# A decoder layer in float32r: two unused SBUF buffers shift the tiles that TensorE reads

## The diff under test

Two buffers that nothing reads or writes are allocated: 96 float32 (384 bytes of each partition) behind x_res, and 24 float32 (96 bytes) behind m_cols. Every tile allocated behind them moves up by 384 bytes, and by 480 from V_odd on. The stated layout is that the tiles that TensorE reads begin at multiples of 256 or 512 bytes of a partition. No instruction, size or order changes.

```diff
         x_res = sb("x_res", [P, BATCH * KT, DIM], F32)
+        sb("space", [P, 96], F32)
         xTH = sb("xTH", [P, KT, SEQ], F32R)
         xTL = sb("xTL", [P, KT, SEQ], F32R)
         raw = sb("raw", [P, CHUNK], F32)
...
         m_cols = sb("m_cols", [P, KT, STACK + HPG], F32)
 
+        sb("more_space", [P, 24], F32)
         V_odd = sb("V_odd", [P, KT, DIM], F32)
         oTH_more = sb("oTH_more", [P, SEQ], F32R)
         oTL_more = sb("oTL_more", [P, SEQ], F32R)
```

## What the kernel has to compute

```python
x = x + attn(layernorm(x))                 # 16 heads of 32, biases on q, k, v, o
x = x + cross(layernorm(x), ctx_512)       # causal, keys and values from the first 512 rows of a 128-wide context
h = gelu(layernorm(x) @ proj1.T + b1)      # 512 -> 2048
x = x + h @ proj2.T + b2                   # 2048 -> 512
```

## Baseline

| | before |
|---|---|
| measured time, median of 3 | 1122.56 us |
| span of the profiled execution | 1120.8 us |
| TensorE matmuls, busy | 1090.9 us, 97% |
| TensorE weight loads, busy | 762.6 us, 68% |
| VectorE, ScalarE, GpSimd busy | 677.5, 477.5, 455.8 us |
| granted TensorE clock | 0.999 |
| DMA | 110.29 MB, mean 98 GB/s |

### One profiled run, no edit

How to read it: one execution, slowest core, us unless ns; L and a number is a source line. 1 busy time by engine, 2 the same in 40 slices (tenths; PEclk the granted TensorE clock), 3 DMA queues, 4 the chain that set the end, 5 groups by cost and what they waited for, 6 DMA issues and landing times.

```text
span 1120.8 us, 15755 instructions
## 1 busy us (share of the span) xinstructions
PE 1090.9 (97%) x5712; PEld 762.6 (68%) x5712; DVE 677.5 (60%) x1303; ACT 477.5 (43%) x792; POOL 455.8 (41%) x416
## 2 busy tenths in 40 slices
PE   6899999999999999999999999999999999999998
PEld 5656666666666655665666666658878887887886
DVE  6677776677667778778787797844543224324222
ACT  6364464556545756645555556551221112111110
POOL 1257444444556766656546586862010001001000
PEclk9999999999999999999999999999999999999999
DMA  8833442333334446445445446303201001001001
GB/s 278 268 107 114 121 129 76 101 107 95 108 106 140 122 133 174 121 129 163 153 124 177 123 142 188 86 1 102 96 1 38 1 1 37 0 0 38 1 1 38
DMA packets 73736, 110.29 MB, mean 98 GB/s; under 512 B 6976, under 2 KB 45888, under 8 KB 71744
## 3 DMA queue, kind: packets, MB, share of 16 engines
q1 hardware_dynamic: 70864, 102.00, 30.3%
q0 software_dynamic: 2080, 6.82, 2.1%
q10 hardware_dynamic: 720, 0.54, 0.1%
HBM read 71.58 MB, written 37.75 MB: 98 GB/s over the span
## 4 chain that ended last, share of the span: by engine, by line
PE 86%; POOL 5%; ACT 3%; DVE 2%; issue 2%; DMA 1%; SPq 0%; DVEq 0%; ACTq 0%; POOLq 0%
PE PS L1091 18%; PE PS L1092 18%; PE PS L1093 18%; PE PS L1230 11%; PE PS L1214 9%; PE PS L1197 9%; POOL P_sum L868 3%; PE PS L1217 1%; ACT PT L1009 1%; PE PS L1225 1%; PE PS L1121 1%; ACT stackQ L991 1%; POOL P_sum L874 1%; POOL oTL L857 1%; DMA stackK<-scratch 1%
## 5 line engine op out<-in xcount | busy, mean ns | idle before, releaser
L1009 ACT ACTIVATE PT<-PS 128x512 f32<-128x512 f32 (+1 forms) x432 | 229.0, 590 | 152.5 <-PE PS L1214 65.9
L868 POOL TENSOR_TENSOR P_sum<-PT 128x512 f32<-128x512 f32 x128 | 161.9, 1284 | 242.2 <-ACT PT L1009 234.8
L1448 DVE TENSOR_REDUCE m_cols<-PS 128x1 f32<-128x512 f32 x256 | 164.9, 684 | 61.0 <-PE PS L1197 60.2
L1197 PE MATMUL PS<-stackK,stackQ 96*128 96x512 f32 (+3 forms) x512 | 164.1, 378 | 4.9 <-ACT PT L1009 1.7
L1535 DVE CAST hidH<-hid 128x512 fp32r<-128x512 f32 x64 | 28.8, 451 | 224.6 <-ACT hid L1063 221.9
L1063 ACT ACTIVATE hid<-PS,b1c 128x512 f32<-128x512 f32 x64 | 44.0, 690 | 277.8 <-PE PS L1093 275.8
L1214 PE MATMUL PS<-stackQ,stackK 100*128 100x512 f32 (+3 forms) x512 | 160.0, 382 | 2.2 <-ACT stackQ L991 1.8
L874 POOL TENSOR_TENSOR P_sum<-P_sum,PT 128x512 f32<-128x512 f32 x112 | 141.8, 1288 | 6.6 <-ACT PT L1009 2.3
L1454 DVE CUSTOM_DVE_ANT_0 PS<-PS,mask_qk 128x128 f32<-128x128 f32 (+3 forms) x256 | 120.0, 517 | 36.4 <-PE PS L1197 36.3
L1462 DVE RECIPROCAL P_sum<-PS 128x512 f32<-128x512 f32 x32 | 107.5, 3358 | 47.5 <-PE PS L1230 47.0
L1214 PEld LDWEIGHTS PS<-stackQ,stackK 100*128 100x128 f32 x512 | 91.4, 191 | 55.9 <-ACT stackQ L991 25.7
(11 more groups left out here) (128 smaller groups left out, 1755.2 us busy)
## 6 DMA issues: line engine op xcount, KB each, us to landing
scratch<-stage SPq DMA_DIRECT2D x128, 256.0 KB, 2.9
stackK<-scratch SPq DMA_DIRECT2D x62, 256.0 KB, 3.9
stackQ<-scratch SPq DMA_DIRECT2D x46, 256.0 KB, 3.8
stackQ<-scratch SPq DMA_DIRECT2D x18, 512.0 KB, 4.7
stackK<-scratch SPq DMA_DIRECT2D x60, 128.0 KB, 4.1
stackQ<-scratch SPq DMA_DIRECT2D x28, 128.0 KB, 3.7
PT<-wT SPq DMA_DIRECT2D x3, 1024.0 KB, 8.8
x_res<-x SPq DMA_DIRECT2D x3, 1024.0 KB, 9.1
```

Of the source, the lines that this page charges most:

```text
L868: pool.tensor_tensor(P_sum[:, h, :], PT[:, h, :], PT[:, 4 + h, :], ALU.add).then_inc(p_added, 1)
L1009: nc.scalar.activation(PT[:, slot:slot + heads, q0:SEQ], PS[:, BANK["T", u, i], 0:heads * width].rearrange("p (h n) -> p h n", h=heads), A ...
L1197: mm = nc.tensor.matmul(dst[:, a, :], stackQ[0:STACK, par, h + a, q * P:(q + 1) * P], stackK[0:STACK, par, h + a, 0:n], start=a == 0, stop ...
L1448: nc.vector.tensor_reduce(m_cols[:, q, STACK + h:STACK + h + heads], bank, AX.X, ALU.max).then_inc(s_done, 1)
```

## Forecast, written ahead of the run

The prediction took TensorE to bound the kernel, with 86% of the chain of waits its own. It took 3,400 x 1.5 ns = 5 us off 1122.6 us, giving 1117.5 us, range 1098 to 1125.

## Measured

New time over old: 0.9927, so faster.

The changed kernel takes 1114.86 us (median of 4 runs, 1114.08 to 1116.33) against 1122.66 us for the kernel before, measured beside it: ratio 0.9927, 95% interval 0.9915 to 0.9939, a gain of 7.8 us. The span of the profiled execution falls from 1120.8 to 1113.3 us.

A forecast was written before the change was run, and what follows sets the result against it.

The forecast's parts named there:

- TensorE sets the time and only its reads can gain: Whole kernel: 86% of the chain of waits is TensorE's own; transfers and other engines lie off the path nearly everywhere.
- 15 to 21 ns are lost per product: 512-column products, down and up stages: 228 and 234 ns each against 213 ns streaming; whole loss about 60 us.
- The mis-sized term: Some 3,400 products of 512 columns on the path: 1.5 ns less for each, 5 us in all.
- an extra read at the start of a tile that is not aligned: TensorE's reads of tiles: an extra read at a tile's start goes away, allowed at 1.5 ns for each product.
- The strongest way to the other side: TensorE's reads of weights and moving data that now begin alike collide: 1.5 ns more per product, 1127.5 us; slower 0.17.

## Review

### Why the prediction was right, and what in it was not

The forecast was 1117.5 us with a range of 1098 to 1125 and faster as the likeliest outcome; the kernel takes 1114.86 us instead of 1122.66. The main cause of the gain: in `up`, the first projection of the feed-forward part, the weight tile (in FH and FL) and the streamed tile (in xTH and xTL) now begin at the same place modulo 256 bytes (96 apart before), and a product of 512 columns then starts every 226.7 ns instead of every 234. With the 96-byte buffer alone, which removes this distance and aligns neither tile to 256, the kernel takes 1113.81 us (ratio 0.9918, 0.9901 to 0.9935); with the 384-byte buffer alone, which puts xTH at a multiple of 512 and keeps the distance, 1123.47 us (1.0011).

**That TensorE sets the time and only its reads can gain: right.** The feed-forward part got 6.8 us shorter and TensorE's busy time from 760 us on fell by 8.15 us, while the busy times of VectorE, ScalarE and GpSimd there stayed within 0.2 us.

**That 15 to 21 ns are lost per product: right as a bound, but most of it stays.** The prediction set the pitch in `up` against 512 columns / 2.4 GHz = 213.3 ns. Of these 234 - 213.3 = 21 ns, 13.4 remain in every layout that was run; 226.7 ns was the smallest mean pitch of float32r products of 512 columns that load 128-column weights. The Trainium skill, "TensorE: Matmul & The Clock Gate", section "Wait — 56ns, not 53.3ns?", puts the fixed cost of back-to-back matmuls at about 2.5 ns once warm, 215.7 ns from start to start for 512 columns; the runs here, in float32r with a weight load for each product, do not reach that.

**The mis-sized term: 1.5 ns off each of 3,400 products, 5 us.** It was neither 1.5 ns nor 3,400 products. `up` gained 234.2 - 226.7 = 7.5 ns on 64 x 12 = 768 products, 5.8 us. `down`, the second projection, streams FH and FL against weights from hidH and hidL; it gained 230.0 - 226.7 = 3.3 ns on the 57 of its 64 chunks that follow an `up` chunk, 684 products, 2.3 us, and had only inherited the delay. Together that is 8.0 us, an estimate from one chunk of each; 7.7 us of it lie behind the first `down` product. There the profiles show 6.8 us with both buffers, where one wait of 0.7 us for the `down` weights hidL had come in, and 7.7 us with the 96-byte buffer alone, where it had not. A cost too small on products too many came to 5 us, not far from the 7.8 us measured: that was partly luck.

The remaining products of 512 columns, some 1,890 in the attention part, gave only some 0.4 us (an estimate from the starts in the two profiles), and the traces show two reasons. In 1,120 of them, the score products among them, both tiles lie behind both buffers, so their distance was 0 before and after. The other 768 had a distance, and gained as `up` did where they follow each other densely (234 to 226.7 ns). But most stand in threes between score products, which use 96 or 100 of TensorE's 128 rows. There the first of the three keeps 236 ns to the next start, and the second goes only from 235 to 233 (medians). Apart from the kernel, when every third product has 100 instead of 128 rows, the pitch is 233 ns with or without a distance: the two costs do not add. That the row changes are what holds up the threes in the kernel too is argued from this and not shown by a change to the kernel.

**The mechanism, an extra read at the start of a tile that is not aligned: wrong.** With all tiles another 32 bytes further, so that none begins at a multiple of 64, the kernel takes 1115.13 us (0.9927), the whole gain. The prediction saw the fact that spoke against it, `down` streaming a tile 32 bytes off and yet being the quicker, and used it only to make the gain smaller. The same rows say more. The tiles fall into two classes, xTH and xTL behind the first buffer, FH, FL, hidH and hidL behind both. Both stages load weights of the second class, and differ in whether the stream is of that class too. The two shifts, 384 and 480 bytes, differ by 96, so the change alters one thing besides the alignment, the place of one class relative to the other.

**The strongest way to the other side, that tiles which begin alike collide: the sign was wrong.** Tiles that begin alike are the fast case: in a kernel of such products alone, 36 take 8.32 us with the weights and the stream both at byte 0, and 8.57 us with the weights at 288 and the stream at 128, the pair of before.

The Trainium skill, "SBUF — State Buffer", section "A bandwidth-pool intuition that's wrong (but worth ruling out)", gives TensorE a second, independent read port for weight loads. From that alone one would expect the place of the weights not to matter to the stream; here moving the weights alone by 32 bytes costs 7 ns per product (8.56 against 8.32 us for 36), so in time the two are not independent. What inside the chip couples them was not found.

### What to carry to other kernels

In a stretch where TensorE runs dense 512-column float32r products of equal row counts, let the streamed tile and the weight tile begin at the same place modulo 256 bytes of a partition, and at a multiple of 32; a padding buffer (96 bytes here) is enough, and alignment to 256 as such is not needed. Look at the pitch between starts, not at the length of a record, and at whether a slow stage is slow in itself or only in the first products behind another slow stage. Where row counts change every third or fourth product, expect little of this gain.

### What the runs showed of the hardware that had not been expected

- The pitch depends on the distance of the two start addresses modulo 256 bytes: 226.7 ns at 0, about 229 at 64, about 233 to 234 at 32, 96, 128, 160, 192 and 224.
- A stream that begins at 16 bytes costs about 4 to 5 ns (8.50 and 8.45 us for 36 products against 8.32) even when the weights begin there too; weights at 16 bytes cost nothing.
- A delay outlives its cause: `down` chunks behind an `up` chunk needed about eight products to come back to 226.7 ns, with tiles that in themselves cost nothing.
- Going from 128 to 100 or 96 rows and back every third or fourth product brings 233 ns per product at distance 0; 36 products of 96 rows throughout take 226.7 ns once the first six are over.
